# Second feed-forward layer 54 ticks behind the first, and seven PSUM banks with eight tap buffers for the first 42 chunks

**Trace summary.** How to read it: one execution, slowest core, us unless ns; L and a number is a source line. 1 busy time by engine, 2 the same in 40 slices (tenths; PEclk the granted TensorE clock), 3 DMA queues, 4 the chain that set the end, 5 groups by cost and what they waited for, 6 DMA issues and landing times.

```text
span 2218.8 us, 34600 instructions; the slowest of 8 cores (2198.1 to 2218.8 us)
## 1 busy us (share of the span) xinstructions
PE 2044.6 (92%) x10280; PEld 991.0 (45%) x10386; DVE 1513.8 (68%) x2198; ACT 1140.0 (51%) x1589; POOL 498.5 (22%) x856
## 2 busy tenths in 40 slices
PE   1997999999999999999999656999999999999998
PEld 0443444444444444444444322555555555555553
DVE  3145555487754677636676789789789789788782
ACT  0222233576756588778873775444444444444430
POOL 1000000364413454024450353010101101101111
PEclk9998999999999999999999998999999999999999
DMA  9898999999999799999977320120211111111112
GB/s 198 227 214 232 224 206 276 323 327 317 328 299 312 256 314 313 314 316 323 298 251 237 115 87 34 48 63 21 54 54 39 54 54 39 54 49 39 39 60 74
DMA packets 183843, 392.77 MB, mean 177 GB/s; under 512 B 82566, under 2 KB 91094, under 8 KB 177000
## 3 DMA queue, kind: packets, MB, share of 16 engines
q1 hardware_dynamic: 147736, 278.29, 42.0%
q10 hardware_dynamic: 34048, 91.27, 11.1%
q0 software_dynamic: 1872, 20.97, 6.2%
HBM read 308.03 MB, written 86.02 MB: 178 GB/s over the span
## 4 chain that ended last, share of the span: by engine, by line
PE 65%; DMA 17%; DVE 7%; issue 6%; ACT 3%; POOL 1%; DVEq 0%; SPq 0%; ACTq 0%; POOLq 0%
PE ps L1005 26%; PE ps L1058 18%; PE ps L1020 16%; DMA vr<-v_dram 6%; PE ps L991 4%; DMA v_dram<-gr 3%; DMA wf<-w_prep 3%; DVE cv L647 1%; DMA x1T<-pr 1%; DMA gate_t<-gate_prep 1%; DVE hs L775 1%; DMA x1T<-x_dram 1%; DVE cv L626 1%; DMA gate_t<-gw_dram 1%; ACT gr L834 1%
## 5 line engine op out<-in xcount | busy, mean ns | idle before, releaser
L1005 PE MATMUL ps<-gate_t,x1T 128*128 128x512 bf16 x4513 | 995.9, 380 | 28.1 <-DMA gate_t<-gate_prep 10.3
L1005 PEld LDWEIGHTS ps<-gate_t,x1T 128*128 128x128 bf16 x4608 | 450.7, 98 | 571.1 <-issue 34.2
L1020 PE MATMUL ps<-k3w,m_t 128*128 128x386 bf16 (+1 forms) x2816 | 513.7, 327 | 65.5 <-DVE cv L647 65.0
L1058 PE MATMUL ps<-m_t,hs 128*128 128x512 fp8e4 x2048 | 489.3, 379 | 0.0
L834 ACT ACTIVATE gr<-ps 128x1024 bf16<-128x1024 f32 x288 | 289.3, 1015 | 308.4 <-PE ps L1005 236.2
L861 ACT ACTIVATE cv<-ps,cw_s 128x384 f32<-128x384 f32 (+1 forms) x352 | 200.8, 570 | 435.5 <-PE ps L1020 435.5
L1020 PEld LDWEIGHTS ps<-k3w,m_t 128*128 128x128 fp8e4 x2816 | 272.9, 99 | 295.4 <-issue 108.1
L621 DVE TENSOR_TENSOR pr<-gr,vr 128x1024 bf16<-128x1024 bf16 x256 | 176.0, 688 | 280.8 <-ACT gr L834 232.0
L626 DVE SCALAR_TENSOR_TENSOR cv<-ps,cw_s,cv 128x384 f32<-128x384 f32 (+1 forms) x352 | 210.6, 598 | 147.7 <-ACT cv L861 146.7
L1058 PEld LDWEIGHTS ps<-m_t,hs 128*128 128x128 bf16 x2048 | 200.0, 98 | 205.5
L641 DVE TENSOR_TENSOR acc<-acc,pr 128x1024 f32<-128x1024 f32 x224 | 272.5, 1216 | 0.0
(11 more groups left out here) (101 smaller groups left out, 1417.3 us busy)
## 6 DMA issues: line engine op xcount, KB each, us to landing
vr<-v_dram SPq DMA_DIRECT2D x288, 256.0 KB, 10.5
wf<-w_prep SPq DMA_DIRECT2D x128, 512.0 KB, 12.0
gate_t<-gw_dram SPq DMA_DIRECT2D x27, 2048.0 KB, 12.6
gate_t<-gate_prep POOLq DMA_DIRECT2D x9, 2048.0 KB, 19.9
gw_dram<-gate_t ACTq DMA_DIRECT2D x9, 2048.0 KB, 17.3
xt<-x_tm SPq DMA_DIRECT2D x32, 512.0 KB, 7.7
x_dram<-acc ACTq DMA_DIRECT2D x32, 512.0 KB, 8.6
xt<-x_dram SPq DMA_DIRECT2D x32, 512.0 KB, 3.7
```

Source lines behind the costliest of these rows:

```text
L1005: mm = E.matmul(ps[:, u + h, :], x1T[:, t % 9, kc, :], gate_t[:, unit % 2, kc, 512 * h:512 * h + 512], start=(kc == 0), stop=(kc == DC - 1))
L1020: mm = E.matmul(ps[:, 4 + f % 3, 0:w], m1_t[:, hc, 128 * kc:128 * kc + 128], k3w[p % 2][:, kc, 0:w], start=(kc == 0), stop=(kc == DC - 1))
L1058: mm = E.matmul(ps[:, u + h, :], hs[p % 3][:, kc, 128 * tt:128 * tt + 128], m2_t[:, kc, 512 * h:512 * h + 512], start=(kc == 0), stop=(kc ...
```

**Old kernel.**

- median of 3 runs: 2221.84 us (2220.11 to 2229.22)
- profiled execution: 2220.39 us, span of its slowest core 2218.8 us
- TensorE busy: 2044.6 us (92%)
- VectorE busy: 1513.8 us (68%)
- ScalarE busy: 1140.0 us (51%)
- GpSimd busy: 498.5 us (22%)

**Computes.**

```python
def act_quant(x):      # per token
    scale = 127.0 / clip(max(abs(x), -1), 1e-5)
    return clip(round(x * scale), -128, 127) / scale
def bit_linear(x, w):  # w quantized to -1, 0, 1 times one scale
    return einsum('bsd,hd->bsh', act_quant(x), weight_quant(w))

h = bit_linear(x, w1)                  # 1024 -> 4096
h = depthwise_conv1d(h, conv_w) + b    # 3 taps along the sequence
h = silu(h)
y = bit_linear(h, w2)                  # 4096 -> 1024
x = x + layernorm(y)
```

**Modification.** The second layer of block p is computed 54 ticks after the first instead of 64, so the feed-forward part has 406 ticks instead of 416, beside the tail. Chunks 0 to 41 rotate over seven PSUM banks (4, 5, 6 and the four of the second layer) and eight `cv` buffers; from chunk 42 on it is three banks and four buffers as before. The eight buffers lie where the second layer's weights (`m2_t`) go, so the load of these weights is issued at tick 45, after the SiLU of chunk 41, instead of at tick 1. The second layer's first matmul also waits until the banks are free of chunks 0 to 41.

```diff
-LAG = 2
+LAG = 54
 W1T = HC * NP
-FT = HC * (NP + LAG)
+FT = HC * NP + LAG
+NF1 = 42
+W1_BANK = [(4, 5, 6, 0, 1, 2, 3)[f % 7] if f < NF1 else 4 + f % 3 for f in range(W1T)]
+W1_PREV = [max((g for g in range(max(f - 8, 0), f) if W1_BANK[g] == W1_BANK[f]), default=None) for f in range(W1T)]
+def cv_prev(f):
+    if f < NF1:
+        return f - 8 if f >= 8 else None
+    return f - 4 if f >= NF1 + 4 else None
...
-    return HC * (p + LAG) + (HC * tt + HC - 1) // NTT[p]
+    return HC * p + LAG + (HC * tt + HC - 1) // NTT[p]
...
-    cv, _ = alloc("cv", [128, 4, 384], F32, at=xv_off)
+    cv4, _ = alloc("cv4", [128, 4, 384], F32, at=xv_off)
+    cv8, _ = alloc("cv8", [128, 8, 384], F32, at=gate_off + 16384)
...
+    def cv(f, n):
+        return cv8[:, f % 8, 0:n] if f < NF1 else cv4[:, f % 4, 0:n]
...
-                if tick == NS + 1:
+                if tick == F0 + NF1 + 3:
                     E.wait_ge(s_mm, NS)
+                    E.wait_ge(s_silu, NF1)
                     E.dma_start(out=m2_t[:].bitcast(BF16), in_=m2_d).then_inc(s_m2l, 16)
...
-                    if f >= 4:
-                        E.wait_ge(s_silu, f - 3)
-                    E.activation(cv[:, f % 4, 0:n], ps[:, 4 + f % 3, 0:n], AF.Copy, scale=cw[:, 3 * hc:3 * hc + 1]).then_inc(s_tap, 1)
+                    if cv_prev(f) is not None:
+                        E.wait_ge(s_silu, cv_prev(f) + 1)
+                    E.activation(cv(f, n), ps[:, W1_BANK[f], 0:n], AF.Copy, scale=cw[:, 3 * hc:3 * hc + 1]).then_inc(s_tap, 1)
...
-                    if f >= 3:
-                        E.wait_ge(s_st2, f - 2)
+                    if W1_PREV[f] is not None:
+                        E.wait_ge(s_st2, W1_PREV[f] + 1)
+                    elif W1_BANK[f] < 4:
+                        E.wait_ge(s_ev, NS - 1 + W1_BANK[f] // 2)
                     for kc in range(DC):
-                        mm = E.matmul(ps[:, 4 + f % 3, 0:w], m1_t[:, hc, 128 * kc:128 * kc + 128], k3w[p % 2][:, kc, 0:w],
+                        mm = E.matmul(ps[:, W1_BANK[f], 0:w], m1_t[:, hc, 128 * kc:128 * kc + 128], k3w[p % 2][:, kc, 0:w],
...
-                p, hc = divmod(f, HC)
-                p -= LAG
+                p, hc = divmod(f - LAG, HC)
...
                             if y == 0:
                                 E.wait_ge(s_ev, NS)
+                                E.wait_ge(s_st2, NF1)
                                 E.wait_ge(s_m2l, 16)
```

More of the change, by code:

```diff
@@ L625, in _ @@
                     E.wait_ge(s_tap, f + 1)
-                    E.scalar_tensor_tensor(cv[:, f % 4, 0:n], ps[:, 4 + f % 3, 1:n + 1], cw[:, 3 * hc + 1:3 * hc + 2], cv[:, f % 4, 0:n],
+                    E.scalar_tensor_tensor(cv(f, n), ps[:, W1_BANK[f], 1:n + 1], cw[:, 3 * hc + 1:3 * hc + 2], cv(f, n),
                                            ALU.mult, ALU.add).then_inc(s_st1, 1)
@@ L646, in _ @@
                     E.wait_ge(s_st1, i + 1)
-                    E.scalar_tensor_tensor(cv[:, i % 4, 0:n], ps[:, 4 + i % 3, 2:n + 2], cw[:, 3 * hc + 2:3 * hc + 3], cv[:, i % 4, 0:n],
+                    E.scalar_tensor_tensor(cv(i, n), ps[:, W1_BANK[i], 2:n + 2], cw[:, 3 * hc + 2:3 * hc + 3], cv(i, n),
                                            ALU.mult, ALU.add).then_inc(s_st2, 1)
@@ L874, in _ @@
                             E.wait_ge(s_add, ADDS[-1])
-                    E.activation(hs[p % 3][:, hc, 0:n], cv[:, i % 4, 0:n], AF.Silu, bias=convb[:, hc:hc + 1]).then_inc(s_silu, 1)
+                    E.activation(hs[p % 3][:, hc, 0:n], cv(i, n), AF.Silu, bias=convb[:, hc:hc + 1]).then_inc(s_silu, 1)
                 c = ABS_AT.get(tick)
```

**Effect.** New time over old: 0.9962, so close to no change.

Over 20 runs of each kernel the change took the time from 2227.15 to 2216.15 us (medians). The ratio is 0.9962, 95% interval 0.9945 to 0.9979: 8.4 us faster, with an interval of 4.7 to 12.2, where 13 were forecast. The profiled execution took 2210.24 us, its span 2208.7 us on core 3; the span shown before is core 6's. Disturbed executions are left out of the ratios; some are in the medians.

What follows compares the result with a forecast made beforehand. From 1212 to about 1386 us TensorE was taken to wait for VectorE's second tap add, and to be full afterwards. Sum: 2222 - 10 (distance) - 3 (banks and buffers) = 2209 us, 2200 to 2218 eight times in ten.

Steps and rivals of the forecast that it cites:

- The distance fills idle time worth 10 us: From tick 54, near 1361 us, to about 1386: second-layer work moved forward fills TensorE's idle time, counted as 10 us.
- The step that failed: From about 1386 us: both layers alternate at 1.31 + 1.29 us a tick with TensorE full; no cost counted.
- Banks and buffers are worth 3 us: Up to 1327 us: TensorE can run ahead, but VectorE's 19.2 us idle time stays; 3 us counted, at best 12.
- The late load of the weights could stop both layers: Second layer's 4 MB load landing about 20 us after tick 54 would stop TensorE: about 2229 us; slower 0.05.

**Why the prediction was too large, though right in direction.**

The kernel became faster by 0.38% (interval 0.21% to 0.55%), where 0.58% was forecast; the feed-forward part, which the change acts on (from the end of the last gate matmul to the end of the span), lost 7.2 of its 1006.5 us, where 13 were forecast. The main cause of what was gained: ten ticks of second layer alone leave the end (12.7 us), and the idle time of TensorE in ticks 54 to 63 takes them up at a price of 1.6 us. (A tick is one chunk of 128 features, a block is 32 of them.) The main cause of what is missing: in each of the nine blocks that follow, 0.59 us are lost, 5.3 us in all, because the statistics of a second finished tile of the second layer (mean and variance, 1.37 us of VectorE) now stand in the 16 ticks in which VectorE rounds a block and has no time left. Summed up: 10 + 3 us were forecast, and 11.1 + 1.4 - 5.3 were measured. The errors of the first two terms nearly cancel; the last term was not in the sum. The measured 2216.15 us still lie within the 2200 to 2218 us that were given, but that is no sign that the sum was complete.

- **The distance fills idle time worth 10 us.** Right, and a little low: 12.7 - 1.6 = 11.1 us. VectorE is full in those ticks (10.00 of 10 us from 1350 to 1360 and from 1360 to 1370), and a tick with both layers took 2.61 us there, where one with the first alone had taken 2.45.

- **The step that failed: from tick 64 on the prediction took TensorE as full at 2.60 us a tick, and put at nothing, without a reason, what moving the second layer against the first costs there.** TensorE was 99% busy from 1400 us on, but in 16 of 32 ticks VectorE was at its limit already before the change: 41.90 of 42.33 us, in which 16 ticks of 2.60 us would be 41.6. The distance decides which of VectorE's work for the second layer meets the rounding of the next block. With 54 ticks in place of 64 it is two statistics in place of one; VectorE is then busy for all of 42.90 us, and the block takes 0.57 us longer. Three runs tell this from other causes. With the distance left at 64 ticks and the statistics moved one tick, so that two stand in the stretch, the feed-forward part rose by 5.4 us, to 1011.9. With the distance at 53, which puts one statistic back outside, it fell to 992.6 us, and ticks 64 to 351 took the 751.3 us of before. With the distance of 54 alone and the banks as before, ticks 64 to 351 took 756.7 us, so the banks have no part in it. Moving the statistics by a tick within the stretch changed nothing (999.1 and 999.2 us in place of 999.3): it is the sum over the stretch that counts, not the crowded tick where the gap is seen. That the sum is the cause was formed after the forecasts for these two moves had failed, and the run with 53 ticks would also have agreed with a cause by single ticks. The traces tell the two apart: 16 such ticks take 42.86 us in all five kernels with two statistics in them, whichever ticks these are, and 42.29 or 42.30 in the three with one. What the earlier of the two statistics alone would cost was not run.

- **Banks and buffers are worth 3 us, since VectorE's idle time is behind ScalarE's squares, not behind TensorE.** The mechanism held, the size was high: beside the distance they were worth 1.2 us, by themselves 0.9 (1.4 us up to tick 53, and 0.5 lost behind it). VectorE's idle time before its first tap add is still 18.3 us, of 19.2, and still ends with ScalarE's tap; that the squares are what ScalarE does meanwhile was argued, and no run took them away. TensorE's own wait only moved: with the banks and buffers alone the wait for the second tap add fell from 61.9 to 52.7 us on core 1, and that before the transposes of the first maximum rose from 1.7 to 9.8 us.

- **The late load of the weights could stop both layers.** It did not: from 1180 us on, all of TensorE's waits that the trace lists end with VectorE, and none with a DMA. The load was issued at 1320.7 us and landed 15.8 us later, where 14 had been estimated; the second layer's first matmul started at 1354.3.

The Trainium skill, Perfetto Trace Analysis, section Optimization Strategy, says that the same gap repeating for a stretch on the engine that should be full can mean there isn't enough SBUF or PSUM for the next tile. By that rule the gap in each block would ask for more banks; here it does end with the release of a bank, but its source is VectorE without any idle time for 42.90 us, and with the same three banks from chunk 42 on it was gone at a distance of 53 ticks. The same section of the Trainium skill says that the most contended engine can change over time and that interleaving such regimes may help. This case agrees: interleaving in ticks 54 to 63 gave 11.1 us. It also shows a price: the new interleaving cost 5.3 us in stretches where VectorE, 68% busy over the whole span before, had no idle time.

**What to carry to other kernels.**

A distance in a software pipeline is a phase as well as a delay: after changing it, list for one period which work of each engine falls into which ticks, and sum it over the stretches where an engine other than the main one is full. Here one tick, 53 in place of 54, was worth 6.7 us of the feed-forward part, nearly as much as the ten ticks before it (7.2 us with the banks). More buffers can move a wait without shortening it: with the banks and buffers alone, TensorE's waits on core 1 from 1200 to 1400 us were 68.0 us in all, where they had been 67.5.

**What the runs showed of the hardware.**

The longer pause of TensorE comes with a slower clock, and the clock stays slow for some microseconds behind it. In 1300 to 1320 us, with the 9.7 us pause in it, the mean granted clock after the change is 0.62, where it was 1.00; before, then after:

```profile
1300.00:1320.00 20.00, 11.52 (x66) 5.85 (x67) 18.03 (x31) 14.67 (x24) 10.20 (x19) 1.00 0.19 66
```

```profile
1300.00:1320.00 20.00, 8.23 (x35) 4.21 (x35) 17.71 (x32) 13.64 (x23) 9.95 (x21) 0.62 0.20 66
```

After the pause the weight loads of the next matmuls start 0.32 us apart, and from 1315 us on 0.16 us apart: the two levels, 1.2 and 2.4 GHz. From the timeline after:

```profile
1309.92 0.15 PEld L1039 LDWEIGHTS ps<-k3w,m_t 128*128 128x128 fp8e4 x1
1310.24 0.15 PEld L1039 LDWEIGHTS ps<-k3w,m_t 128*128 128x128 fp8e4 x1 [0.17 <-issue]
...
1315.07 2.42 PEld L1039 LDWEIGHTS ps<-k3w,m_t 128*128 128x128 fp8e4 x15 [0.17 <-issue]
```

Up to tick 42 this cost nothing that can be seen: that tick ended 113.4 us after the last gate matmul, where it was 115.3 (means of the cores). The tick behind it took 5.0 us where it had taken 4.5. There TensorE had paused again, for 4.3 us (3.9 before the change), ahead of the matmuls for the scales, and on core 3 these took 1.62 us at the slower clock, where they had taken 0.91 on core 6 before. From core to core that tick varies (4.1 to 5.3 us before, 4.7 to 5.2 after), so how much of the 0.5 us is the clock's is not shown.
